# Routing: the first round's token list is made in two parts, 12 groups in the chain and 27 in the first expert steps

## The edit

The columns of the first list are cut into 24 (groups 0 to 11) and 54 (groups 12 to 38). The first part is made where the whole list was. The second goes through the same functions in the expert stage: its DVE passes in steps 0 and 1, its 64 matmuls in step 3 on PE, after the group's own, its indices in step 4. The lanes marked for the first part are used again for the second. What the second round's list needs of DVE moves from steps 0 to 5 to steps 5 to 10. POOL waits for the second part's indices before step 12, and two blocks of six steps are unrolled ahead of the loop instead of one.

```diff
--- before.py
+++ after.py
@@ -41,6 +41,7 @@
 SUB = GROUP // P
 GROUPS = TOKENS // GROUP + EXPERTS - 1
 TILES = GROUPS * SUB
+EARLY = 12
 ROUNDS = 2
 WSCALE = 64.0
 SCORE_SCALE = 1.0 / 16.0
@@ -78,11 +79,12 @@
 
 
     whole = GROUPS // LANES
+    peeled = EARLY // LANES
     resume = -(-(GROUPS + L_G2) // LANES)
     last = ROUNDS * GROUPS // LANES
-    for k in range(LANES):
+    for k in range(peeled * LANES):
         body(0, k, 0, None)
-    with eng.Fori(1, whole) as block:
+    with eng.Fori(peeled, whole) as block:
         i = eng.snap(block * LANES)
         for k in range(LANES):
             body(i, k, block, 0)
@@ -315,8 +317,9 @@
         tile_no = take(BATCH * TILES // 2).bitcast(F16)
         lane_no = take(BATCH * P // 2).bitcast(F16)
         lane_hot = take(BATCH * P // 2).bitcast(F16)
-        tile_hot = take(BATCH * TILES // 2).bitcast(F16)
-        tile_one = take(BATCH * TILES // 2).bitcast(F16)
+        LISTS = ((0, 0, EARLY * SUB), (0, EARLY * SUB, TILES - EARLY * SUB), (1, 0, TILES))
+        tile_hot, tile_one = ([whole[:, 0:BATCH * LISTS[0][2]], whole[:, BATCH * LISTS[0][2]:], whole]
+                              for whole in [take(BATCH * TILES // 2).bitcast(F16) for _ in range(2)])
         passed = take(4 * TILES)
         listed = take(4 * TILES)
         token = take(TILES)
@@ -350,7 +353,7 @@
         x_bias = sem("x_bias")
         x_sum = sem("x_sum")
         ALL = ROUNDS * GROUPS
-        LIST_BANK = (4, 1)
+        LIST_BANK = (4, 1, 1)
         LIST_STEP = GROUPS // LANES * LANES
 
         def is_step(i, k, step):
@@ -530,8 +533,10 @@
                                         bass.IndirectOffsetOnAxis(ap=index[:, g * 4 + s:g * 4 + s + 1], axis=0)).then_inc(landed_on, 16)
 
             for step in range(ALL + L_G2):
+                if step == EARLY:
+                    pool.wait_ge(r_index, 2)
                 if step == GROUPS:
-                    pool.wait_ge(r_index, 2)
+                    pool.wait_ge(r_index, 3)
                 if step == GROUPS + L_G2:
                     for r in range(LANES):
                         pool.wait_ge(x_out[r], 32 * len(range(r, GROUPS, LANES)))
@@ -667,17 +672,20 @@
                 pe.matmul(psum[:, r, :], ones16[0:BATCH, :], spread[:, r * 512:(r + 1) * 512], start=False, stop=True)
             pe.matmul(psum[:, 3, 0:16], ones16[0:BATCH, :], totals[:, 0:16], start=True, stop=True).then_inc(r_pos, 1)
 
-            def list_tokens(rnd):
-
-                pe.wait_ge(r_tiles, rnd + 1)
-                tiles = tile_hot.rearrange("p (n b) -> p n b", b=BATCH)
+            def list_tokens(part):
+
+                rnd, first, count = LISTS[part]
+                pe.wait_ge(r_tiles, part + 1)
+                if part == 2:
+                    pe.wait_ge(r_index, 2)
+                tiles = tile_hot[part].rearrange("p (n b) -> p n b", b=BATCH)
                 lanes = lane_hot.rearrange("p (l b) -> p l b", b=BATCH)
                 w = BATCH // 4
                 for b in range(BATCH):
                     q = b // w
                     if b % w == 0:
                         pe.wait_ge(r_lane, 4 * rnd + q + 1)
-                    mm = pe.matmul(psum[:, LIST_BANK[rnd], q * TILES:(q + 1) * TILES], lanes[:, :, b], tiles[:, :, b], start=(b % w == 0), stop=(b % w == w - 1))
+                    mm = pe.matmul(psum[:, LIST_BANK[part], q * count:(q + 1) * count], lanes[:, :, b], tiles[:, :, b], start=(b % w == 0), stop=(b % w == w - 1))
                 mm.then_inc(r_list, 1)
 
             list_tokens(0)
@@ -719,8 +727,10 @@
                                 mm = pe.matmul(y, act16[r2][pa][:, f * GROUP + s * P:f * GROUP + (s + 1) * P],
                                                w2T[pw][:, f, bass.ds(e * DIM, DIM)], start=(f == 0 and pa == 0 and pw == 0), stop=(f == FC - 1 and pw == 1))
                     mm.then_inc(x_y, 1)
+                if is_step(i, k, 3):
+                    list_tokens(1)
                 if is_step(i, k, LIST_STEP):
-                    list_tokens(1)
+                    list_tokens(2)
             pe.wait_ge(r_owner, 1)
             expert_steps(pe, group)
 
@@ -893,32 +903,39 @@
                       dve.tensor_scalar(lane_i[:, cols], where_i[:, cols], P - 1, None, ALU.bitwise_and))
                 chain(dve.tensor_copy(tile_of[:, cols], tile_i[:, cols]), dve.tensor_copy(lane_of[:, cols], lane_i[:, cols]))
 
-            def hot_tiles(rnd):
-
-                dve.tensor_tensor(tile_one.rearrange("p (n b) -> p n b", b=BATCH),
-                                  tile_of[:, rnd * BATCH:(rnd + 1) * BATCH].unsqueeze(1).to_broadcast([P, TILES, BATCH]),
-                                  tile_no.rearrange("p (n b) -> p n b", b=BATCH), ALU.is_equal).then_inc(r_ones, 1)
-
-            def mark_tiles(rnd):
-
-                dve.wait_ge(r_ones, rnd + 1)
-                dve.tensor_tensor(tile_hot.rearrange("p (n b) -> p n b", b=BATCH), tile_one.rearrange("p (n b) -> p n b", b=BATCH),
-                                  mark[:].unsqueeze(1).to_broadcast([P, TILES, BATCH]), ALU.mult).then_inc(r_tiles, 1)
-
-            def indices(rnd):
-
-                dve.wait_ge(r_list, rnd + 1)
-                bank = psum[:, LIST_BANK[rnd], 0:4 * TILES]
+            def hot_tiles(part):
+
+                rnd, first, count = LISTS[part]
+                if part == 2:
+                    dve.wait_ge(r_tiles, 2)
+                dve.tensor_tensor(tile_one[part].rearrange("p (n b) -> p n b", b=BATCH),
+                                  tile_of[:, rnd * BATCH:(rnd + 1) * BATCH].unsqueeze(1).to_broadcast([P, count, BATCH]),
+                                  tile_no.rearrange("p (n b) -> p n b", b=BATCH)[:, first:first + count, :], ALU.is_equal).then_inc(r_ones, 1)
+
+            def mark_tiles(part):
+
+                rnd, first, count = LISTS[part]
+                dve.wait_ge(r_ones, part + 1)
+                dve.tensor_tensor(tile_hot[part].rearrange("p (n b) -> p n b", b=BATCH), tile_one[part].rearrange("p (n b) -> p n b", b=BATCH),
+                                  mark[:].unsqueeze(1).to_broadcast([P, count, BATCH]), ALU.mult).then_inc(r_tiles, 1)
+
+            def indices(part):
+
+                rnd, first, count = LISTS[part]
+                dve.wait_ge(r_list, part + 1)
+                bank = psum[:, LIST_BANK[part], 0:4 * count]
                 by_quarter = "p (q n) -> p q n"
-
-                chain(dve.scalar_tensor_tensor(passed.rearrange(by_quarter, q=4), bank.rearrange(by_quarter, q=4), 0.0,
-                                               quarter[:].unsqueeze(2).to_broadcast([P, 4, TILES]), ALU.is_gt, ALU.mult))
-                chain(dve.tensor_tensor(listed, bank, passed, ALU.add))
-                chain(dve.tensor_reduce(token, listed.rearrange("p (q n) -> p n q", q=4), AX_X, ALU.add))
-                ix = index.rearrange("p (r n w s) -> p r n w s", r=ROUNDS, w=2, s=SUB)[:, rnd]
-                chain(dve.tensor_scalar(empty, token, 0.0, float(SKIPPED), ALU.is_equal, ALU.mult),
-                      dve.tensor_scalar(ix[:, :, 0, :], token.rearrange("p (n s) -> p n s", s=SUB), -1.0, 0.0, ALU.add, ALU.max))
-                dve.scalar_tensor_tensor(ix[:, :, 1, :], token.rearrange("p (n s) -> p n s", s=SUB), -1.0, empty.rearrange("p (n s) -> p n s", s=SUB),
+                there, found = passed[:, 0:4 * count], listed[:, 0:4 * count]
+
+                chain(dve.scalar_tensor_tensor(there.rearrange(by_quarter, q=4), bank.rearrange(by_quarter, q=4), 0.0,
+                                               quarter[:].unsqueeze(2).to_broadcast([P, 4, count]), ALU.is_gt, ALU.mult))
+                chain(dve.tensor_tensor(found, bank, there, ALU.add))
+                chain(dve.tensor_reduce(token[:, 0:count], found.rearrange("p (q n) -> p n q", q=4), AX_X, ALU.add))
+                ix = index.rearrange("p (r n w s) -> p r n w s", r=ROUNDS, w=2, s=SUB)[:, rnd, first // SUB:(first + count) // SUB]
+                tok = token[:, 0:count].rearrange("p (n s) -> p n s", s=SUB)
+                chain(dve.tensor_scalar(empty[:, 0:count], token[:, 0:count], 0.0, float(SKIPPED), ALU.is_equal, ALU.mult),
+                      dve.tensor_scalar(ix[:, :, 0, :], tok, -1.0, 0.0, ALU.add, ALU.max))
+                dve.scalar_tensor_tensor(ix[:, :, 1, :], tok, -1.0, empty[:, 0:count].rearrange("p (n s) -> p n s", s=SUB),
                                          ALU.add, ALU.add).then_inc(r_index, 1)
 
             place_tokens(0)
@@ -978,15 +995,19 @@
                     last.then_inc(x_sum, 1)
 
                 if is_step(i, k, 0):
-                    dve.wait_ge(r_tiles, 1)
                     hot_tiles(1)
                 if is_step(i, k, 1):
-                    dve.wait_ge(r_list, 1)
                     mark_tiles(1)
-                if isinstance(i, int) and 2 <= i + k < 6:
-                    hot_lanes(dve, 1, i + k - 2)
+                if is_step(i, k, 4):
+                    indices(1)
```

(8 more changed lines are left out.)

## What the kernel has to compute

```python
def _L0_xattn_ref(q, k, v):                      # (64, 128, 256) each
    score = jnp.einsum('bci,bcj->bij', k, q) / math.sqrt(l)
    score = jax.nn.softmax(score, axis=0)
    return jnp.einsum('bci,bij->bcj', v, score)

def _moe_forward(hidden_states, router_w, w1, b1, w2, b2):   # E=8, F=512, K=2
    x = hidden_states.reshape(T, h)
    logits = jnp.einsum('th,eh->te', x, router_w)
    topk_logits, topk_idx = jax.lax.top_k(logits, K)
    probs = jax.nn.softmax(topk_logits, axis=-1)
    combine = combine.at[jnp.arange(T)[:, None], topk_idx].add(probs)
    hmid = jax.nn.gelu(jnp.einsum('th,efh->etf', x, w1) + b1[:, None, :], approximate=False)
    y = jnp.einsum('etf,ehf->eth', hmid, w2) + b2[:, None, :]
    return jnp.einsum('eth,te->th', y, combine).reshape(s, b, h)

x = x + _L0_xattn_ref(_layernorm(x), ctx_1024, ctx_1024)
x = x + _L0_ffn_ref(_layernorm(x), router_w, w1, b1, w2, b2)
```

## The kernel as it stood

| | |
|---|---|
| time, median of 3 | 781.82 us (781.28 to 781.90) |
| the profiled execution | 781.94 us, span 780.0 us |
| mean granted clock of TensorE | 0.948 |
| PE busy | 713.4 us, 91% of the span |
| PEld / DVE / ACT / POOL busy | 80% / 74% / 53% / 68% |
| first gather issued | 293.73 us from the span's start |

### Profiler output for the unedited kernel

One profiled execution on the slowest core, in us unless ns is written; L12 is line 12 of the kernel. 1 busy time (PEld: TensorE's weight loads), 2 busy tenths in 40 slices (PEclk: granted clock), 3 DMA queues, 4 the chain that ended last, 5 costly groups with the idle time before them and its releaser, 6 DMA issues. The chain is left out here.

```text
span 780.0 us, 21687 instructions
## 1 busy us (share of the span) xinstructions
PE 713.4 (91%) x5803; PEld 622.1 (80%) x5804; DVE 577.8 (74%) x1369; ACT 410.7 (53%) x724; POOL 532.0 (68%) x690
## 2 busy tenths in 40 slices
PE   5998998999998455999999999999889999999995
PEld 4776776888887354999999999989769999999994
DVE  5998997999998567867767676466557676676764
ACT  4999995677667402444454444234334444544441
POOL 4665997888886207577777777637677777777763
PEclk9999999999999556999999999889999999999998
DMA  6885453569896704456465655524455444444430
GB/s 218 255 261 182 163 175 121 162 186 287 269 292 241 264 0 133 140 151 189 152 197 164 185 178 170 158 69 139 122 156 157 141 144 137 132 132 143 127 111 1
DMA packets 73496, 128.80 MB, mean 165 GB/s; under 512 B 9563, under 2 KB 46436, under 8 KB 73328
## 3 DMA queue, kind: packets, MB, share of 16 engines
q0 software_dynamic: 23104, 68.43, 29.4%
q1 hardware_dynamic: 50352, 59.87, 24.2%
HBM read 86.18 MB, written 47.59 MB: 171 GB/s over the span
## 5 line engine op out<-in xcount | busy, mean ns | idle before, releaser
L1074 ACT ACTIVATE work<-psum,b1T 128x256 f32<-128x256 f32 x312 | 131.0, 471 | 258.2 <-PE psum L696 258.2
L696 PE MATMUL psum<-work,w1T_high 128*128 128x256 f16 x1248 | 213.1, 276 | 2.7 <-ACT work L1082 2.7
L719 PE MATMUL psum<-w2T_high,slots 128*128 x1248 | 209.5, 273 | 0.6 <-issue 0.5
L696 PE MATMUL psum<-work,w1T_low 128*128 128x256 f16 x624 | 172.3, 276 | 0.0
L719 PE MATMUL psum<-w2T_low,slots 128*128 x624 | 170.5, 273 | 0.0
L960 DVE CAST slots<-work 128x512 f16<-128x512 f32 x156 | 70.7, 453 | 110.4 <-ACT work L1074 109.6
L696 PEld LDWEIGHTS psum<-work,w1T_high 128*128 x1248 | 123.4, 99 | 18.7 <-issue 3.1
L719 PEld LDWEIGHTS psum<-w2T_high,slots 128*128 128x128 f16 x1248 | 118.9, 98 | 14.3 <-issue 1.6
L529 POOL DMA_INDIRECT slots<-rows_first,slots x86 | 91.2, 1060 | 54.6 <-DVE slots L921 28.7
L554 POOL DMA_INDIRECT rows_second<-slots x78 | 81.9, 1051 | 55.5 <-issue 33.4
L962 DVE TENSOR_TENSOR slots<-work,slots 128x512 f16<-128x512 f32 x156 | 109.1, 699 | 5.4
(11 more groups left out here) (126 smaller groups left out, 1098.7 us busy)
## 6 DMA issues: line engine op xcount, KB each, us to landing
rows_first<-slots SPq DMA_DIRECT2D x32, 514.0 KB, 4.7
work<-in_ctx SPq DMA_DIRECT2D x64, 256.0 KB, 3.8
slots<-in_x SPq DMA_DIRECT2D x32, 256.0 KB, 3.7
work<-in_L_ffn_w SPq DMA_DIRECT2D x32, 256.0 KB, 2.8
work<-in_x SPq DMA_DIRECT2D x32, 256.0 KB, 3.2
slots<-rows_first,slots POOLq DMA_INDIRECT x86, 3.6
rows_second<-slots POOLq DMA_INDIRECT x78, 3.1
slots<-rows_second,slots POOLq DMA_INDIRECT x78, 3.8
```

Of the source, the lines that this page charges most:

```text
L696: mm = pe.matmul(h, w1T[pw][:, f, c, bass.ds(e * P, P)], xT[r2][:, (px * HC + c) * GROUP:(px * HC + c + 1) * GROUP], start=(c == 0 and px ...
L719: mm = pe.matmul(y, act16[r2][pa][:, f * GROUP + s * P:f * GROUP + (s + 1) * P], w2T[pw][:, f, bass.ds(e * DIM, DIM)], start=(f == 0 and p ...
L1074: last = act.activation(act32[r2][:, f * GROUP:(f + 1) * GROUP], psum[:, 2 + 2 * r2 + f // 2, (f % 2) * GROUP:(f % 2 + 1) * GROUP], ACT.Ge ...
```

## A guess before measuring

Bounds: a serial chain up to the first gather, then TensorE, busy without a break from about 309 to 555 us. Sum: 11 - 1.4 + 2 - 5.4 = 6.2 us slower, so 788.0 us, range 783.0 to 793.0.

## Timing with the edit

Run time stayed within half a per cent, up by 0.46%.

The changed kernel took 784.82 us (median of 11 runs, 781.96 to 786.61) against 781.26 us for the kernel before on the same chips (12 runs): a ratio of 1.0046, 95% interval 1.0033 to 1.0058, so 3.6 us slower. The profiled execution took 783.54 us, with a span of 781.6 us.

A forecast was written before the change was run, and what follows sets the result against it.

The forecast's parts named there:

- the pace of the list: First list's 64 small matmuls: 173 ns each, set by loading strided weights, not clock or columns; 24 columns save 0.7 us.
- VectorE's moved work: Expert stage: VectorE's added passes, two of 1.9 us, later two of 2.76 us in busy steps, should mostly fit.
- one where the clock is mostly higher: Window of the same 64 list matmuls at a mostly higher clock: 11.08 us, against 11.10 us for the first list.
- The chain: Serial stretch from the table's store to the first gather, one engine working at a time: about 5.4 us saved.
- the passes: Chain: two VectorE passes of 2.76 us each shrink to about 0.9 us each, 3.7 us saved.
- the index steps: Chain, after the list: operations such as 0.48 us for 312 elements shrink, saving about 1 us.
- The added list: Step 3 on TensorE: a second pass of 64 matmuls over the other 54 columns adds 11 us.
- a wait of TensorE: TensorE's wait before the second group's first layer hides 1.4 us of the added list.
- The clock: Behind the added list: granted clock lowered, about 4 us of dense work at half rate lose 2 us.
- The prediction's way to the other side: If columns set the pace: chain's list falls about 6 us, added one costs about 8, no clock loss; 779 us; faster 0.09.

The follow-up runs named there:

- The run with PSUM: The changed kernel, with the small operand of the second round's two long VectorE passes read from a float32 copy in PSUM: 787.82 us, ratio 1.0088.

## Afterwards

### Why the prediction was right on the sign and too high on the size

The prediction was 788.0 us (6.2 us slower); measured were 784.8 against 781.3 us, 3.6 us slower. The direction was right. Of the terms of its sum the pace of the list was mis-sized, in two places, and the cost of VectorE's moved work was put at nothing.

**The main cause of the outcome.** The split by itself costs nothing. What makes the kernel slower is where the second round's work on VectorE was moved: two passes of 2.75 us, now in steps 5 and 6, hold up GpSimd, which issues the gathers and scatters and has only some 0.3 us to spare in a step of 5.69 us. Its instructions beneath them took 2.71 and 3.87 us instead of 1.0, gathered rows came late, and TensorE lost 3.9 us between groups 5 and 10. Moving the second round's passes alone, with the list left whole, made the kernel 5.4 us slower (786.9 us), of which its trace shows 3.9. Moving the two long ones to step 1 within the changed kernel, with a buffer of their own, took it to 781.4 us, level with the kernel before.

**The pace of the list.** The prediction put the list at one pace of 173 ns for each matmul, however many columns it has: "neither clock nor, I infer, columns set its pace of 173 ns each; the loading of the strided weights does". The clock part holds, the column part does not: 97 ns with 24 columns, 135 with 54, 177 with 78. Both lists of the kernel before have 78 columns, so their equal times could say something of the clock and nothing of the columns. The window that it read as one where the clock is mostly higher is 50 us long; the list in it ran half at 1.00 and half at 0.50, with medians of 176 and 178 ns, which bears its reading of the clock out. The term was mis-sized in the chain (0.7 us allowed, 4.8 measured) and in step 3 (11 us allowed, 8.3 measured).

The list reads its columns 128 bytes apart. From 24 to 54 columns one more costs 1.27 ns, from 54 to 78 it costs 1.75 ns, where a dense matmul of this kernel with 256 columns takes 0.43 ns each at full clock (109 ns from start to start). The Trainium skill's page "SBUF — State Buffer" (section "Door 1: The DMA port swizzle") says that each access that crosses to a new 16-byte line of SBUF pays a penalty. The trace agrees; no run here changed the stride alone, so this cause is argued and not shown.

**The chain.** Forecast were 5.4 us saved, measured 9.3 up to the first gather and 9.0 up to the first layer of the first group: the passes 3.6 (3.7 forecast), the index steps 1.0 (about 1), the list 4.8 (0.7).

**The added list.** Forecast were 11 us less 1.4 hidden in a wait of TensorE; measured 8.3 less 1.4. Another 1.1 us was won because the clock rose in the middle of group 0's first layer; the kernel with the list whole and only the passes moved won about as much, so this is not owed to the split.

**The clock.** Forecast were 2 us lost behind the list, and 2.0 were measured: group 1's first layer ran mostly at 0.50. With the list cut into four lots of 16 matmuls in four steps the granted clock stayed at 1.00, and the kernel went from 781.4 to 778.7 us, the one variant that beat the kernel before (781.5), by 2.8 us.

**VectorE's moved work.** That it "should mostly fit" was true of VectorE and missed the engine that it disturbs. The trace of before had the sign: beneath the same two passes, at 295.83 and 299.05 us, two gathers took 2.70 and 2.92 us instead of 0.95. They cost nothing there, for GpSimd was groups ahead. Behind step 5 it is not.

**Why it came out near.** Start from the forecast of 6.2 us: the chain gave 3.6 us more than forecast, the added list cost 2.7 less, the clock's earlier rise gave 1.1, GpSimd's delay cost 3.9 and the change of rounds 0.5, which makes 3.2 us, the difference of the two traces counted from the start of the chain. Without the last two the kernel would have been 1.2 us faster, as its groups 2 to 5 were. The errors had opposite signs, so the forecast sign was partly luck. The prediction's way to the other side, in which the columns do set the pace, had this part of the mechanism right, and its price of 8 us for the added list. Its 779 us left out the 1.4 us hidden in the wait; by its own terms it comes to 777.7, and it too put the moved passes at nothing.

### What to carry to other kernels

Cutting a serial chain pays by what leaves it, but what is put in its place into a stage bound by TensorE costs its full time. Here 64 strided matmuls in one piece cost 8.3 us and another 2.0 us of clock behind them; in four lots they cost only their own time. When work is moved to another step, look not at its engine's slack alone but at the engines whose instructions lengthen beneath it in the old trace, and at the slack that these have in the new place. Two equal durations show only that what differed between them does not matter; they say nothing of what was the same in both.

### What the runs showed of the hardware

GpSimd's indirect DMA instructions take 0.95 to 1.02 us when nothing holds them. In the six traces 39 of them began beneath a VectorE pass over float16 with both inputs in SBUF (passes of 1.2 to 2.8 us; counted are those that began at least 0.06 us after the pass and 0.25 us before its end). Every one ended 0.82 to 1.23 us after the pass had, however early it had begun: it is held until the pass is over and then takes about its usual time. The longest, 3.87 us, ended 1.19 us after its pass. A gather already under way when a pass began was not held (0.95 us from 295.45 us in the kernel before, the pass from 295.83). With one input in PSUM as float32, a pass of 5.34 us left all eight instructions beneath it at 0.98 to 1.02 us.

The run with PSUM changed two things, the second stream from SBUF and the rate of the pass. The shorter operations of the expert stage tell them apart. Two of them are the same float32 operation of 0.48 us on 128x256 elements. One adds the bias and has both inputs in SBUF (L966, after the change, with the gather beneath it):

```profile
323.94 0.88 DVE L966 SCALAR_TENSOR_TENSOR slots<-slots 128x256 f32<-128x256 f32 x2 [0.35 <-issue]
324.04 1.25 POOL L532 DMA_INDIRECT slots<-rows_first,slots  x1 [0.30 <-issue]
```

The other adds the result and has one input in PSUM (L976, in the kernel before):

```profile
326.12 0.87 DVE L976 SCALAR_TENSOR_TENSOR slots<-psum,slots 128x256 f32<-128x256 f32 x2
326.22 0.98 POOL L529 DMA_INDIRECT slots<-rows_first,slots  x1 [0.30 <-issue]
```

Counted as above over the six traces, all 239 instructions that began beneath the operation with one input in PSUM took 0.97 to 1.00 us. Of 71 beneath the one with both in SBUF, 61 took 1.08 to 1.27 us and ended 0.82 to 0.89 us after it; in the other ten cases VectorE's operation itself took 0.52 to 0.55 us. All 173 beneath the split's subtraction (0.69 us, float32 and float16, both in SBUF) took 1.12 to 1.33 us. So the second input from SBUF is enough, without float16's rate. But it is not the only way: the split's cast, with one input in SBUF and 0.43 us for 512 elements where the subtraction takes 0.69, held all 33 (1.11 to 1.25 us). What makes the long passes costly is their length: a hold lasts at most as long as the operation.

The Trainium skill's page "GPSIMD Engine Reference" (section "1. Specifications") names the SBUF interfaces as shared with VectorE, with contention from VectorE instructions in a 2-port perf mode or with two SBUF inputs. The trace agrees for two SBUF inputs, in float16 and in float32; whether the cast ran in such a mode no run here shows.

The pace of the strided small matmuls did not depend on the clock: in the second list of the kernel before, with 78 columns, 176 ns from start to start at 1.00 and 178 at 0.50.
